# One chain of cross-attention blocks: softmax transposes in 64-row halves, scores three pairs ahead, weights split by GpSimd

## The chip, the cores and the metric

The kernel runs on one core of one Trainium2 chip. The metric is the device time of one execution in microseconds. TensorE is called PE here, its weight loads PEld, VectorE DVE, ScalarE ACT, GpSimd POOL and the queue of SyncE SPq, as in the rows of the profile.

## What is computed

Batch 16, 128 tokens of width 128, and a context of 120 rows of width 96. Four networks follow each other, 22 stages in all: 14 attentions (7 on the tokens themselves with 128 keys, 7 on the context with 120 keys) and 8 feed-forward layers. Cut to one attention and one layer of the last network:

```python
def _heads(t): b, n, _ = t.shape; return t.reshape(b, n, HEADS, DIM_HEAD).transpose(0, 2, 1, 3)
def _mha(q, k, v):
    attn = jax.nn.softmax(jnp.einsum('bhqd,bhkd->bhqk', q, k) * SCALE, axis=-1)
    out = jnp.einsum('bhqk,bhkd->bhqd', attn, v)
    return out.transpose(0, 2, 1, 3).reshape(b, n, h * d)
...
h = _ln(x, ln1_g[i], ln1_b[i]); q, k, v = jnp.split(h @ w_qkv[i], 3, axis=-1)
x = _mha(_heads(q), _heads(k), _heads(v)) @ w_sa_o[i] + b_sa_o[i] + x
h = _ln(x, ln2_g[i], ln2_b[i]); q = h @ w_q[i]; k, v = jnp.split(context @ w_kv[i], 2, axis=-1)
x = _mha(_heads(q), _heads(k), _heads(v)) @ w_ca_o[i] + b_ca_o[i] + x
h = _ln(x, ln3_g[i], ln3_b[i])
x = jax.nn.gelu(h @ w_ff1[i] + b_ff1[i], approximate=False) @ w_ff2[i] + b_ff2[i] + x
```

There are 16 heads of 64 columns, so q, k and v are 1024 wide. The second network alone has 16 heads of 8 columns; its two attentions are called thin, and their heads lie in slots of 32 rows. All arithmetic is float32.

## The kernel before, in words

Every engine runs its own program, and semaphores join them. An attention works through eight groups of two batch rows (`GB = 2`, `NG = 8`). Six of the eight are a loop (`Fori`) of two groups per turn. In a group the 16 heads of each batch row are four quads of four heads, so eight quads (numbered q), taken in four pairs. A pair is worked on in a round. The steps, with the functions and the lines of the profile:

- `chunk_of_qk` (L950 to L952): q and k for two batch rows, 128 of the 1024 columns at a time: eight chunks, four in a thin attention. Each product is three passes over numbers that are split into a high and a low part (`three_passes`: low by high, high by low, high by high). A chunk fills one bank of PSUM, `qk_bank(c)`, which is `qk_ps` for even and `o_ps` for odd chunks, and is copied out to `qkT`: even chunks by ACT (L488), odd ones by DVE (L733).
- `project_v` (L950 to L952 on `y_ps`): values, four pieces of 512 columns per group. DVE (L745) and ACT (L493) take two each to `v_sb`.
- `scores` (L992): for a pair, 16 score blocks; the two quads lie in rows 0 to 63 and 64 to 127 of TensorE's array and write to two banks of `score_ps`. Each float32 product is two records in the trace, so a pair has 16 records.
- `row_max` (L724, DVE), `exponentials` (L503, ACT, four heads one by one with a sum each), `inverse_sum` (L729, DVE), `normalise` (L409, POOL): the softmax of one quad.
- `transpose_probs` (L1001): four 128x128 transposes of one quad into one of two banks, `pT_ps[q % 2]`, one record each; `evacuate_pT` (L509, ACT) copies the bank to `pT`.
- `weigh_values` (L1013): probabilities by values of one pair into `o_ps`, the two quads in two halves of the array's columns; `evacuate_out` (L754, DVE) copies it to `outT`.
- `project_out` (L1027): the output product of one batch row into `y_ps`; `add_y` (L708, DVE) adds it to `xs`. Then come the statistics of the next layer norm, `normalise_rows` (L673), `transpose_rows` (L946, into `qk_ps`) and `take_hT` (L696 to L701) for the group after the next.
- `split_part` (L657, L659, DVE): in each of the six groups of the loop, one sixth of the next attention's weights is split into high and low parts.

The order is written out by hand on every engine. On PE a round is: scores of the pair two ahead (`P = n + 2`), weighing of the pair, transposes of the next pair's first quad, a chunk, transposes of its second quad, another chunk; values and output products lie between, in rounds three and four above all. A wait stands on the instruction that needs it or on one ahead of it in the engine's sequencer, and holds what is queued behind.

## Time and profile before

| | |
|---|---|
| median of three runs | 3147.47 us (3147.02 to 3149.79) |
| the profiled execution | 3149.02 us, its span 3147.2 us |
| mean granted clock of PE | 0.996 of 2.4 GHz |
| busy share of the span | PE 96%, PEld 85%, DVE 69%, ACT 70%, POOL 38% |
| two groups of a full attention on the tokens | 51.4 us |
| two groups of a full attention on the context | 50.7 us |
| two groups of a thin attention | 43.4 us |

A matmul's record begins when it starts to be fed and ends by a model, so records of PE overlap; what a product costs is read from the distance between the starts of equal records, which is called its pitch below. "issue" in a row is a wait that no semaphore explains.

### The profile page before, as it was taken

To read this page: it belongs to the slowest core of one execution; us is meant where nothing else is said; L and a number is where in the kernel's file an instruction comes from. 1 tells how busy PE (TensorE), PEld (TensorE's weight loads), DVE (VectorE), ACT (ScalarE), POOL (GpSimd) and SP (SyncE) were. 2 spreads that over 40 slices of the span, in tenths; PEclk is the share of its full clock that TensorE was granted. 3 is DMA by queue.
4 is the path that set the end of the run, shared out by engine and by line. 5 is a ranking of instruction groups with operands and counts; after the bars stand their busy time and mean duration, and the time that the engine had idled before them with its cause. 6 is when DMAs were issued, how large, how long until landed. Compare 5 with 4: busy or idle time off the path is not lost.

```text
span 3147.2 us, 90565 instructions
## 1 busy us (share of the span) xinstructions
PE 3011.3 (96%) x29824; PEld 2673.2 (85%) x29824; DVE 2171.8 (69%) x5332; ACT 2191.5 (70%) x9028; POOL 1195.8 (38%) x1324
## 2 busy tenths in 40 slices
PE   7999999889899999999999999999899999999998
PEld 6888887777788888888888888888888888888888
DVE  6777767777776777666677666777666776767665
ACT  5777767767767777667777567777577777677775
POOL 2333354434433333443333333333333333333332
PEclk9999999999999999999999999999999999999999
DMA  3000000010000000000000000000000000000000
GB/s 103 0 4 2 0 1 11 0 30 5 17 18 1 21 8 4 21 8 0 21 8 17 8 9 20 8 1 17 16 1 20 8 0 21 11 0 1 1 0 15
DMA packets 39456, 36.21 MB, mean 12 GB/s; under 512 B 13008, under 2 KB 33744, under 8 KB 39088
## 3 DMA queue, kind: packets, MB, share of 16 engines
q1 hardware_dynamic: 39216, 33.14, 3.8%
q8 instruction: 135, 2.21, 0.3%
q14 instruction: 105, 0.86, 0.1%
HBM read 32.09 MB, written 1.05 MB: 11 GB/s over the span
## 4 chain that ended last, share of the span: by engine, by line
PE 62%; ACT 17%; issue 9%; DVE 9%; POOL 2%; DVEq 1%; ACTq 0%; DMA 0%; POOLq 0%; SPq 0%
ACT probs L503 13%; PE y_ps L1027 11%; PE score_ps L992 9%; PE o_ps L1013 8%; PE pT_ps L1001 8%; DVE negmax L724 4%; PE qk_ps L950 3%; PE o_ps L950 3%; PE qk_ps L951 3%; PE qk_ps L952 3%; PE o_ps L951 3%; PE o_ps L952 3%; PE y_ps L950 2%; POOL probs L409 2%; ACT v_sb L493 1%
## 5 line engine op out<-in xcount | busy, mean ns | idle before, releaser
L503 ACT ACTIVATE probs<-score_ps,negmax 128x128 f32<-128x128 f32 (+1 forms) x3584 | 1270.9, 384 | 752.1 <-DVE negmax L724 725.1
L409 POOL TENSOR_TENSOR probs<-probs,rinv 128x480 f32<-128x480 f32 (+1 forms) x896 | 910.9, 1017 | 1685.7 <-DVE rinv L729 1685.7
L503 ACT ACTIVATION_READ_ACCUMULATOR probs<-score_ps,negmax 128x1 f32 x3584 | 810.2, 226 | 0.0
L724 DVE TENSOR_REDUCE negmax<-score_ps 128x4 f32<-128x480 f32 (+1 forms) x896 | 595.0, 666 | 37.0 <-issue 19.1
L1001 PE MATMUL pT_ps<-ident,probs 128*128 128x128 f32 (+1 forms) x3584 | 535.7, 278 | 25.1 <-POOL probs L409 25.0
L992 PE MATMUL score_ps<-qkT 64*128 64x120 f32 (+3 forms) x7168 | 520.3, 284 | 28.6 <-ACT probs L503 18.7
L509 ACT ACTIVATE pT<-pT_ps 120x512 f32<-120x512 f32 (+1 forms) x896 | 529.3, 615 | 22.0 <-PE pT_ps L1001 15.7
L992 PEld LDWEIGHTS score_ps<-qkT 64*128 64x128 f32 (+1 forms) x7168 | 436.3, 187 | 115.9 <-issue 50.6
L1013 PE MATMUL o_ps<-pT,v_sb 120*64 120x128 f32 (+3 forms) x7168 | 489.6, 279 | 7.5 <-ACT pT L509 7.5
L1001 PEld LDWEIGHTS pT_ps<-ident,probs 128*128 128x128 f32 (+1 forms) x3584 | 400.0, 139 | 91.6 <-issue 43.5
L1013 PEld LDWEIGHTS o_ps<-pT,v_sb 120*64 120x64 f32 (+3 forms) x7168 | 379.5, 133 | 61.5 <-ACT pT L509 7.4
L1027 PE MATMUL y_ps<-wo_sb,outT 128*128 128x128 f32 x3328 | 414.5, 277 | 17.2 <-ACT v_sb L493 16.4
L1027 PEld LDWEIGHTS y_ps<-wo_sb,outT 128*128 128x128 f32 x3328 | 389.3, 192 | 35.9 <-issue 35.9
L733 DVE TENSOR_SCALAR qkT<-o_ps 128x512 f32<-128x512 f32 (+1 forms) x402 | 272.9, 679 | 204.7 <-PE o_ps L952 202.9
L754 DVE COPY outT<-o_ps 128x512 f32<-128x512 f32 (+1 forms) x448 | 308.2, 688 | 44.0 <-PE o_ps L1013 38.6
L729 DVE RECIPROCAL rinv<-sums 128x4 f32<-128x4 f32 x896 | 157.0, 175 | 253.9 <-ACT probs L503 249.6
L488 ACT ACTIVATE qkT<-qk_ps 128x496 f32<-128x496 f32 (+1 forms) x396 | 244.5, 617 | 24.5 <-PE qk_ps L952 24.5
L708 DVE TENSOR_TENSOR xs<-y_ps,xs 128x128 f32 (+3 forms) x288 | 92.0, 320 | 179.5 <-PE y_ps L1027 156.0
L950 PE MATMUL o_ps<-h_lo,w_hi 128*128 128x256 f32 x597 | 200.4, 336 | 8.5 <-DVE outT L754 8.2
L950 PE MATMUL qk_ps<-h_lo,w_hi 128*128 128x256 f32 x609 | 195.5, 321 | 9.4 <-ACT qkT L488 5.8
L745 DVE COPY v_sb<-y_ps 120x512 f32<-120x512 f32 (+1 forms) x208 | 143.6, 690 | 42.5 <-PE y_ps L952 41.3
L951 PE MATMUL qk_ps<-h_hi,w_lo 128*128 128x256 f32 x609 | 172.5, 283 | 0.0
(112 smaller groups left out, 4760.4 us busy)
## 6 DMA issues: line engine op xcount, KB each, us to landing
w_raw<-L_xattn_w_qkv SPq DMA_DIRECT2D x12, 512.0 KB, 4.5
w_raw<-L_xattn_w_kv SPq DMA_DIRECT2D x8, 384.0 KB, 5.3
wo_sb<-L_xattn_w_sa_o SPq DMA_DIRECT2D x8, 256.0 KB
w_raw<-L_xattn_w_q SPq DMA_DIRECT2D x4, 512.0 KB, 3.6
wo_sb<-L_xattn_w_ca_o SPq DMA_DIRECT2D x8, 256.0 KB
obias<-out_biases SPq DMA_DIRECT2D x1, 1408.0 KB, 11.9
w_raw<-L_xattn_Wq SPq DMA_DIRECT2D x2, 512.0 KB, 4.6
wo_sb<-L_xattn_Wo SPq DMA_DIRECT2D x4, 256.0 KB
```

The source lines that it names most:

```text
L409: nc.gpsimd.tensor_tensor(p, p, r, ALU.mult).then_inc(probs_ready, 1)
L503: e = nc.scalar.activation(probs[:, q % 4, h, 0:keys], score_bank(q)[:, h, 0:keys], ACT.Exp, bias=negmax[:, q % 4, h:h + 1], accum_out=sum ...
L509: nc.scalar.activation(pT[0:keys, q % 4, :, :], pT_ps[q % 2][0:keys, :, :], ACT.Copy)\
L724: nc.vector.tensor_reduce(negmax[:, q % 4, :], score_bank(q)[:, :, 0:keys], AX.X, ALU.max, negate=True).then_inc(negmax_ready, 1)
L733: nc.vector.tensor_scalar(qkT[:, par, c, 0:GN + GB * a.keys], bank[:, 0:GN + GB * a.keys], a.root_scale, None, ALU.mult).then_inc(odd_qk_r ...
L754: nc.vector.tensor_copy(outT[rows, m // 2, chunks, :], o_ps[rows, :].rearrange("p (c s) -> p c s", c=4)).then_inc(outT_ready, 1)
L950: nc.tensor.matmul(dst, l_hi, r_lo, start=True, stop=False)
L951: nc.tensor.matmul(dst, l_lo, r_hi, start=False, stop=False)
L992: m = nc.tensor.matmul(score_bank(2 * r + odd)[:, h, 0:a.keys], qkT[lo:lo + a.space, par, c, i * S:(i + 1) * S], qkT[lo:lo + a.space, par, ...
L1001: m = nc.tensor.transpose(pT_ps[q % 2][0:keys, h, :], probs[:, q % 4, h, 0:keys], ident[:, :])
L1013: m = nc.tensor.matmul(o_ps[lo:lo + a.space, h * S:(h + 1) * S], v_sb[0:a.keys, par, q // 4, c * 128 + lo:c * 128 + lo + a.space], pT[0:a. ...
L1027: m = nc.tensor.matmul(y_ps[:, 0:D], outT[:, slot, c, :], wo_sb[:, a.slot, c, :], start=(c == 0), stop=(c == a.chunks - 1))
```

## The change

- `transpose_probs` takes a pair at once. Each 128x128 transpose becomes two of 64 rows: the first 64 rows of all eight heads go to bank `pT_ps[0]`, the last 64 to `pT_ps[1]`, in turn. So a pair has 16 transposes with 64 moving columns. Its wait is now an instruction of its own (`hold`, on the new semaphore `pe_held`) and wants both quads. `evacuate_pT` still makes two copies per pair, now one per bank, each in eight pieces of 64 columns.
- On PE a round is: weigh the values of the pair, transpose the next pair, scores of the pair three ahead. Then come the chunks: 0 to 3 in round one, 4 to 7 in round two, over three banks (`qk_ps`, `y_ps`, `o_ps` in turn). Values and output products fill rounds three and four. Values go to `qk_ps` (the last piece to `o_ps`), and the rows of the group after the next to `y_ps`.
- Chunks 0, 3 and 6 are copied out by ACT, 1, 2, 4, 5 and 7 by DVE.
- `split_part` moves from DVE to POOL, between the normalising of quads 7 and 8.
- The start of an attention makes three pairs of scores ahead of the loop instead of two and transposes one pair; the last group before a feed-forward layer has a function of its own, and a plain layer's first four activations move into it on ACT.

```diff
         def qk_bank(c):
-            return (qk_ps, o_ps)[c % 2]
+            return (qk_ps, y_ps, o_ps, qk_ps, y_ps, o_ps, qk_ps, y_ps)[c]
...
             def transpose_probs(Q, q, keys):
-                pe.wait_ge(probs_ready, Q + 1)
-                for h in range(4):
-                    m = nc.tensor.transpose(pT_ps[q % 2][0:keys, h, :], probs[:, q % 4, h, 0:keys], ident[:, :])
-                m.then_inc(pT_in_psum, 1)
+                hold(pe, probs_ready, Q + 2, pe_held)
+                for odd in range(2):
+                    for h in range(4):
+                        for half in range(2):
+                            rows = slice(half * 64, half * 64 + 64)
+                            m = nc.tensor.transpose(halves(pT_ps[half])[0:keys, odd, h, :],
+                                                    probs[rows, q % 4 + odd, h, 0:keys], ident[rows, rows])
+                m.then_inc(pT_in_psum, 2)
...
             def evacuate_pT(Q, q, keys):
-                act.wait_ge(pT_in_psum, Q + 1)
-                nc.scalar.activation(pT[0:keys, q % 4, :, :], pT_ps[q % 2][0:keys, :, :], ACT.Copy)\
-                    .then_inc(pT_ready, 1)
+                act.wait_ge(pT_in_psum, Q + 2)
+                for half in range(2):
+                    nc.scalar.activation(pT[0:keys, q % 4:q % 4 + 2, :, half * 64:half * 64 + 64],
+                                         halves(pT_ps[half])[0:keys, :, :, :], ACT.Copy).then_inc(pT_ready, 1)
...
+                    pe.wait_ge(v_ready, v_after)
+                    weigh_values(a, n, 0, par)
                     transpose_probs(Q + 2, 2, a.keys)
                     scores(a, n + 3, 3, par)
+                    pe.wait_ge(hT_ready, a.stage * NG + g + 2)
+                    qk(0)
+                    pe.wait_ge(y_taken, y_before + 1)
+                    qk(1)
+                    pe.wait_ge(outT_ready, n + 2)
+                    qk(2)
+                    pe.wait_ge(act_qk_ready, act_before + b.qk_count(0))
+                    qk(3)
+                    pe.wait_ge(dve_qk_ready, dve_before + b.qk_count(2))
+                    weigh_values(a, n + 1, 2, par)
                     transpose_probs(Q + 4, 4, a.keys)
+                    pe.wait_ge(act_qk_ready, act_before + b.qk_count(3))
+                    scores(b, n + 4, 4, 1 - par)
+                    if not b.thin:
+                        qk(4)
+                        pe.wait_ge(outT_ready, n + 3)
+                        qk(5)
+                        qk(6)
+                        pe.wait_ge(dve_qk_ready, dve_before + b.qk_count(4))
+                        qk(7)
+                        pe.wait_ge(dve_qk_ready, dve_before + b.qk_count(5))
+                    weigh_values(a, n + 2, 4, par)
                     transpose_probs(Q + 6, 6, a.keys)
+                    scores(b, n + 5, 5, 1 - par)
+                    v(0, qk_ps)
+                    project_out(a, g * GB, n + 2, 0)
+                    v(1, qk_ps)
+                    weigh_values(a, n + 3, 6, par)
+                    transpose_probs(Q + 8, 8, b.keys)
+                    scores(b, n + 6, 6, 1 - par)
...
+                    v(2, qk_ps)
+                    pe.wait_ge(outT_ready, n + 5)
+                    v(3, o_ps)
+                    pe.wait_ge(hT_affine, hT_done)
+                    project_out(a, g * GB + 1, n + 4, 1)
```

PE at the head of the loop of the first attention, before: scores, weighing, and the next pair's two quads of transposes with a chunk between (L992 scores, L1013 weighing, L1001 transposes, L950 to L952 the chunk; "x7" is seven more of the same).

```order
L992 MATMUL score_ps<-qkT 128x128 [waits exp_ready]
L992 MATMUL score_ps<-qkT 128x128 x7
...
L1013 MATMUL o_ps<-pT,v_sb 64x128 [waits odd_qk_ready,v_ready]
L1013 MATMUL o_ps<-pT,v_sb 64x128 x7
...
L1001 MATMUL pT_ps<-ident,probs 128x128 [waits probs_ready]
L1001 MATMUL pT_ps<-ident,probs 128x128 x3
...
L950 MATMUL qk_ps<-h_lo,w_hi 128x256 [waits hT_affine,even_qk_ready,hT_ready]
L951 MATMUL qk_ps<-h_hi,w_lo 128x256
```

PE at the same place now, round one up to the first chunk (L1072 weighing, L1061 transposes, L1047 scores, L1016 the chunk; the ISA rows are instructions of the sequencer).

```order
L1067 ISA [waits v_ready]
L1068 REGISTER_ALU [waits pT_ready]
L1072 MATMUL o_ps<-pT,v_sb 64x128 [waits outT_ready]
L1072 MATMUL o_ps<-pT,v_sb 64x128 x7
...
L1061 MATMUL pT_ps<-ident,probs 128x64 [waits probs_ready]
L1061 MATMUL pT_ps<-ident,probs 128x64 x15
...
L1047 MATMUL score_ps<-qkT 128x128 [waits exp_ready]
L1047 MATMUL score_ps<-qkT 128x128 x7
...
L1016 MATMUL qk_ps<-h_lo,w_hi 128x256 [waits hT_ready]
```

The scores have moved behind the transposes, the transposes are one block of 16 with half the moving columns, and no chunk lies between them. PE now, from the last chunk of round one (chunk 3, in `qk_ps`) to round two's weighing, transposes and scores:

```order
L1016 MATMUL qk_ps<-h_lo,w_hi 128x256 [waits act_qk_ready]
...
L1067 ISA [waits dve_qk_ready]
L1072 MATMUL o_ps<-pT,v_sb 64x128 [waits outT_ready,pT_ready]
L1072 MATMUL o_ps<-pT,v_sb 64x128 x7
...
L1061 MATMUL pT_ps<-ident,probs 128x64 [waits probs_ready]
L1061 MATMUL pT_ps<-ident,probs 128x64 x15
...
L1042 ISA [waits act_qk_ready]
L1047 MATMUL score_ps<-qkT 128x128 [waits exp_ready]
```

The weighing of round two now waits for a copy of DVE (chunk 2, which fills `o_ps`) that is queued there behind two row maxima and chunk 1. POOL in the loop now (L434 normalises a quad, L459 and L461 split a sixth of the weights):

```order
L434 TENSOR_TENSOR probs<-probs,rinv 128x512 [waits rinv_ready]
L459 ISA [waits w_loaded]
L459 COPY w_hi<-w_raw 128x512
...
L461 REGISTER_ALU [waits w_hi_ready]
L461 TENSOR_TENSOR w_lo<-w_raw,w_hi 128x512
...
L434 TENSOR_TENSOR probs<-probs,rinv 128x512 [waits rinv_ready]
```

Before, these two normalising rows stood next to each other but for the add of the output bias, and the split lay on DVE.

## Rows read from the trace of the kernel before

**Rows 1.** The page: busy time of the engines, the chain that ended last, and the transposes.
```profile
PE 3011.3 (96%) x29824; PEld 2673.2 (85%) x29824; DVE 2171.8 (69%) x5332; ACT 2191.5 (70%) x9028; POOL 1195.8 (38%) x1324
...
PE 62%; ACT 17%; issue 9%; DVE 9%; POOL 2%; DVEq 1%; ACTq 0%; DMA 0%; POOLq 0%; SPq 0%
...
L1001 PE MATMUL pT_ps<-ident,probs 128*128 128x128 f32 (+1 forms) x3584 | 535.7, 278 | 25.1 <-POOL probs L409 25.0
```
**Rows 2.** The tile outT on DVE: eight copies and the next, per two groups; tokens, context, thin.
```profile
L754 DVE COPY outT<-o_ps x9: 680/691/692, 1431.7 to 1483.1; 128x512 f32<-128x512 f32 x9
...
L754 DVE COPY outT<-o_ps x9: 680/692/693, 1635.4 to 1686.1; 128x512 f32<-128x512 f32 x9
...
L754 DVE COPY outT<-o_ps x9: 671/673/695, 732.7 to 776.1; 64x512 f32<-64x512 f32 x9
```
**Rows 3.** Busy time (instructions) in one attention each: tokens, context, thin; clock at the end.
```profile
1379.50:1584.50 205.00, 202.39 (x2030) 179.21 (x2028) 141.68 (x329) 148.78 (x624) 76.44 (x80) 1.00 0.03 9
1584.50:1770.00 185.50, 182.76 (x1855) 162.69 (x1855) 130.17 (x311) 136.49 (x582) 67.98 (x73) 1.00 0.04 11
710.90:879.00 168.10, 151.74 (x1594) 127.23 (x1593) 127.21 (x313) 127.09 (x566) 69.22 (x75) 0.99 0.03 9
```
**Rows 4.** Timeline of a group on the tokens: start, length, engine, line, operation, count.
```profile
1500.96 1.09 PE L1013 MATMUL o_ps<-pT,v_sb 128*64 128x128 f32 x16
1501.98 0.19 PEld L950 LDWEIGHTS y_ps<-w_lo,h_hi 128*128 128x128 f32 x1 [0.17 <-issue]
1502.78 1.03 PE L1001 MATMUL pT_ps<-ident,probs 128*128 128x128 f32 x8
1503.99 1.10 ACT L509 ACTIVATE pT<-pT_ps 128x512 f32<-128x512 f32 x2
1504.26 2.02 PE L1027 MATMUL y_ps<-wo_sb,outT 128*128 128x128 f32 x16 [0.23 <-ACT v_sb L493]
1506.21 1.16 PE L992 MATMUL score_ps<-qkT 64*128 64x128 f32 x16
1507.31 1.09 PE L1013 MATMUL o_ps<-pT,v_sb 128*64 128x128 f32 x16
1508.52 0.68 DVE L754 COPY outT<-o_ps 128x512 f32<-128x512 f32 x1
1509.12 0.68 DVE L724 TENSOR_REDUCE negmax<-score_ps 128x4 f32<-128x512 f32 x1
...
1514.71 0.19 PEld L950 LDWEIGHTS qk_ps<-h_lo,w_hi 128*128 128x128 f32 x1
...
1515.43 0.46 PEld L1001 LDWEIGHTS pT_ps<-ident,probs 128*128 128x128 f32 x4
```
**Rows 5.** Five short windows: the first loads of a transpose block, then of a score block.
```profile
1514.32 0.14 PEld L1001 LDWEIGHTS pT_ps<-ident,probs 128*128 128x128 f32 x1 [0.17 <-issue]
...
1514.32 0.20 PEld L1001 LDWEIGHTS pT_ps<-ident,probs 128*128 128x128 f32 x2 [0.17 <-issue]
...
1512.20 0.18 PEld L992 LDWEIGHTS score_ps<-qkT 64*128 64x128 f32 x1
...
1512.20 0.19 PEld L992 LDWEIGHTS score_ps<-qkT 64*128 64x128 f32 x2
...
1512.20 0.30 PEld L992 LDWEIGHTS score_ps<-qkT 64*128 64x128 f32 x4
```
**Rows 6.** Waits of PEld, 1380 to 1584.5 (tokens): total us, times, longest.
```profile
PEld y_ps L1027 <- issue: 3.4, 8, 0.4
PEld qk_ps L950 <- ACT qkT L488: 2.5, 4, 0.7
```
**Rows 7.** Waits of PEld, 711 to 879 (thin).
```profile
PEld pT_ps L1001 <- POOL probs L409: 9.7, 15, 1.1
PEld score_ps L992 <- ACT probs L503: 6.0, 7, 1.7
```
**Rows 8.** Groups of instructions on DVE and POOL, two groups on the tokens, 1431.7 to 1483.1.
```profile
L659 DVE TENSOR_TENSOR w_lo<-w_raw,w_hi x2 | 1.4, 692 | 0.2
...
L657 DVE CAST w_hi<-w_raw x2 | 0.8, 416 | 0.0
...
L409 POOL TENSOR_TENSOR probs<-probs,rinv 128x512 f32<-128x512 f32 x16 | 16.7, 1042 | 31.5 <-DVE rinv L729 31.5
```

More of the change, by code:

```diff
@@ L418, in normalise_first, with split_part, part @@
             def normalise_first(a):
-                for q in range(4):
+                for q in range(6):
                     normalise(a.number * 64 + q, q, a.keys)
+            def split_part(a, matrix, half):
+                hold(pool, w_loaded, (a.number + 1) * (16 * QKV_DMAS), pool_held)
+                cols = slice(half * 512, half * 512 + 512)
+                def part(t):
+                    return t.rearrange("p a n -> p (a n)")
+                raw = part(w_raw[:, bass.ds(matrix, 1), cols])
+                hi = part(w_hi[:, a.slot, bass.ds(matrix, 1), cols])
+                lo = part(w_lo[:, a.slot, bass.ds(matrix, 1), cols])
+                nc.gpsimd.tensor_copy(hi, raw).then_inc(w_hi_ready, 1)
+                pool.wait_ge(w_hi_ready, a.number * W_PARTS + matrix * 2 + half + 1)
+                nc.gpsimd.tensor_tensor(lo, raw, hi, ALU.subtract).then_inc(w_split, 1)
             def attention(a, nxt):
@@ L786, in take_first_group @@
                 row_max(Q + 3, 3, a.keys)
+                if not a.thin:
+                    evacuate_v(a, n + 1, 0, 1, o_ps)
                 take_hT(a.stage, 1, 1)
                 inverse_sum(Q + 2, 2)
+                row_max(Q + 4, 4, a.keys)
+                row_max(Q + 5, 5, a.keys)
+                if not a.thin:
+                    evacuate_v(a, n + 3, 0, 3, o_ps)
                 if between is not None:
@@ L791, in take_first_group, with group @@
                 inverse_sum(Q + 3, 3)
+                inverse_sum(Q + 4, 4)
             def attention(a, nxt):
-                following = next_attention(a, nxt)
-                def group(g, par, pair, last_pair, last, part=None):
+                def group(g, par, pair, last_pair, last):
                     Q = a.number * 64 + g * QUADS
@@ L836, in group, with v, update @@
-                    add_y(a.stage, g * GB, 1)
+                            evacuate_qk(b, g + 1 if b is a else 0, 1 - par, c, qk_bank(c))
+                    def v(i, bank):
+                        if on and not b.thin:
+                            evacuate_v(b, v_after + i, 1 - par, i, bank)
+                    def update(i):
+                        dve.wait_ge(xbias_ready, a.stage * NG + g + 1)
+                        add_y(a.stage, g * GB + i, 1)
+                    evacuate_out(a, n, 0)
@@ L853, in group @@
-                    if on:
+                        qk(4)
+                        qk(5)
+                        if last_pair and not last and isinstance(nxt, FeedForward):
+                            split_w1(nxt)
+                        qk(7)
+                        if crossing:
+                            split_context(two_ahead[1], par)
+                            context_rest(two_ahead[1], par, (nxt if last_pair else a).turn * NG + two_ahead[1])
+                        inverse_sum(Q + 8, 8)
@@ new lines, in group, with last_group @@
+                    v(3, o_ps)
+                    pe.wait_ge(hT_affine, hT_done)
+                    project_out(a, g * GB + 1, n + 4, 1)
+                def last_group(g, par, f, Q, n, y_before, v_after):
+                    pe.wait_ge(v_ready, v_after)
+                    weigh_values(a, n, 0, par)
+                    transpose_probs(Q + 2, 2, a.keys)
+                    scores(a, n + 3, 3, par)
+                    pe.wait_ge(w1_split, f.number + 1)
+                    if not f.gated:
+                        pe.wait_ge(hT_ready, f.stage * NG + 1)
+                        hidden_chunk(f, 0, 0, 0)
+                        hidden_chunk(f, 0, 1, 0)
+                        pe.wait_ge(exp_ready, Q + 6)
+                        hidden_chunk(f, 0, 2, 0)
+                        hidden_chunk(f, 0, 3, 0)
+                    pe.wait_ge(y_taken, y_before + 1)
+                    transpose_rows(f.stage, 1, y_ps)
+                    weigh_values(a, n + 1, 2, par)
+                    transpose_probs(Q + 4, 4, a.keys)
+                    pe.wait_ge(exp_ready, Q + 8)
+                    pe.wait_ge(hT_affine, f.stage * NG + 2)
+                    if not f.gated:
+                        pe.wait_ge(hT_ready, f.stage * NG + 2)
+                        for c in range(FC):
+                            hidden_chunk(f, 1, c, 1)
+                    project_out(a, g * GB, n + 2, 0)
+                    weigh_values(a, n + 2, 4, par)
+                    transpose_probs(Q + 6, 6, a.keys)
+                    if not f.gated:
+                        pe.wait_ge(hid_ready, f.number * 32 + 2)
+                        transpose_rows(f.stage, 2)
+                    weigh_values(a, n + 3, 6, par)
+                    if f.gated:
+                        hidden(f, 0, 0)
+                    project_out(a, g * GB + 1, n + 4, 1)
+                    if f.gated:
+                        transpose_rows(f.stage, 2)
+                        hidden(f, 1, 1)
@@ L1200, in feed_forward @@
             def feed_forward(f, nxt):
-                n = f.attentions * 32
                 def second(g, par):
```

428 lines of the change are left out of this document (188 added, 240 removed).

## The prediction, made before the result was known

> **What bounds the kernel now.** The page was read first: PE is busy for 96% of the span and holds 62% of the chain that ended last [rows 1]. A busy PE is not yet a full one, so the next question was whether it ever waits. The copies of the tile outT, four per group, give the period: two groups last 51.4 us on the tokens, 50.7 us on the context and 43.4 us in a thin attention [rows 2]. In the stretches of whole attentions PE is busy for 202.4 of 205.0 us on the tokens and 182.8 of 185.5 us on the context, while ACT stands at 148.8 and DVE at 141.7 [rows 3]. So in the twelve wide attentions PE's own work sets the time, and what another engine does faster is worth nothing. The thin ones differ: 151.7 of 168.1 us, and the waits there are transposes waiting for POOL's probabilities (9.7 us) and scores waiting for ACT's exponentials (6.0 us) [rows 7].
>
> Then PE's work was priced by pitch in the timeline [rows 4]. A whole transpose: eight in 1.03 us, a record lasts 0.28 us [rows 1], so (1.03 - 0.28) / 7 = 0.107 us each. A whole float32 product of the same 128 columns (L1027): (2.02 - 0.28) / 15 = 0.116 us per record. A score record, which has 64 rows: (1.16 - 0.28) / 15 = 0.059 us, half of that: two records run at once in the two halves of the array's rows. Rows 5 show the same for their loads: two score loads end only 0.01 us after one alone, and the next two begin 0.11 us later. The loads of a transpose block follow at 0.06 us (0.20 - 0.14) [rows 5], well inside the 0.107, so the moving columns set a whole transpose's pitch, not its load.
>
> **The halves.** Removed: 8 whole transposes per pair, 8 x 0.107 = 0.86 us. Added: 16 halves. No row shows a transpose of 64 rows. Below, it costs half the columns with both halves at once: 8 x 0.054 = 0.43 us per pair. Above, each half costs as much as a whole one, one after the other: 16 x 0.107 = 1.71 us. The nearest row is the score block, with the same halves of the array, two banks in turn and the same number of stationary columns, so two halves at once are taken; then the load, 0.06 us, is a little longer than the 0.054 us of columns: 8 x 0.06 = 0.48 us. With 3584 / 8 = 448 pairs [rows 1] the sum is (0.48 - 0.86) x 448 = **-170 us**, with the ends (0.43 - 0.86) x 448 = -193 and (1.71 - 0.86) x 448 = +381.
>
> The Trainium skill (TensorE: Matmul & The Clock Gate, section on LDWEIGHTS) speaks against this: a load's time goes by its columns and not by its rows, so that loading 64 rows takes as long as loading 128. The number of loads per pair doubles from 8 to 16, and if by that rule all 16 had to follow one another at 0.06 us, the block would last 0.96 us and the gain would be gone. This is rival one below.
>
> **The changes of shape.** The array also pauses where its division changes: the first load after a weighing block comes 1.02 us after that block's start (1500.96 to 1501.98), 0.2 us more than 15 pitches of 0.054 [rows 4]. Before, a round has three such changes (whole to scores, scores to weighing, weighing to whole); now it has three as well (whole to weighing, weighing to halves, scores to whole), since halves and scores divide the array alike. This is costed at nothing; if halves and scores did not share a division, a fourth pause of 0.2 us would cost 0.2 x 448 = 90 us.
>
> **Waits in wide groups.** Two waits of the old order go: the output product in round four (3.4 us in eight groups, 0.4 each) and a chunk that waited for ACT's copy of the one before in the same bank (2.5 us, 0.3 per group) [rows 6], together 0.7 us, since the ring now has three banks. One comes: round two's weighing needs `o_ps`, which holds chunk 2 until DVE has copied it. From the start of the weighing in round one: weighing 1.02, transposes 0.50, scores 1.10 (1506.21 to 1507.31), chunks 0.72 each (1514.71 to 1515.43) [rows 4]. Chunk 2's last record ends at about 4.9 us and PE could weigh again at 5.6 us. DVE takes its outT copy at 1.2 (1507.31 to 1508.52), its two row maxima from 2.75 to 3.95 (0.60 apart, 1508.52 to 1509.12), chunk 1 from 4.3 and chunk 2 from 5.0 to 5.7 us. With the signal and the sequencer's waits that are queued behind it, weighing starts 0.2 to 0.5 us late; 0.4 is taken. Five other joints (chunk 3 for ACT's copy of chunk 0, chunk 7 for chunk 4, round three's weighing for chunk 5, the second output product for the shaped rows, the next group for the values) come out 0.1 to 1 us early by the same table. Net -0.3 us; -0.2 is taken for what the table misses, for 90 groups (twelve attentions of eight, less the last groups before six feed-forward layers): **-18 us**, with ends -0.7 x 90 = -63 and, if each of the six joints were 0.3 us late, (1.8 - 0.7) x 90 = +99.
>
> **Thin groups.** Scores three pairs ahead give the chain from scores over exponentials to POOL one more round. The waits of rows 7 are (9.7 + 6.0) / 8 = 2.0 us per group; a thin round two now has no chunks, so ACT's two exponentials and two copies are the longer side there, and 1.6 of the 2.0 are taken, 16 x 1.6 = **-26 us** (ends 0 and -32). ACT, busy for 127.1 / 8 = 15.9 us per group [rows 3], allows it: 21.7 - 1.5 - 1.6 = 18.6.
>
> **What is hidden.** The split on POOL: the nearest rows are 0.69 and 0.42 us for it on DVE and 1.04 us for a normalising of the same 128x512 on POOL [rows 8], so 1.1 to 2.1 us for each of 66 wide and 12 thin groups. POOL waits 31.5 of 51.4 us for DVE's sums, and quad 8 is wanted by PE a round after it can be normalised; the split would have to last over 5 us to show. ACT's copies of the transposes keep their 512 columns (two in 1.10 us, [rows 4]). DVE gains the fifth chunk (0.69) and loses the split (1.1). The new `hold` blocks PE's sequencer until POOL is done with both quads, and weights, scores and chunks behind it wait too; by the table these probabilities are ready about 3 us earlier. Starts and ends of the attentions (eight feed-forward layers) are put at nothing, within 1 us each.
>
> **Sum.** -170 - 18 - 26 = -214 us. The profiled execution took 3149.0 us (span 3147.2), 1.5 us more than the median; 3149.0 - 214 = 2935 us, and 2935 us is also what I give for the median.
>
> **Rivals.**
> *One: the halves take turns.* For it: no row shows two transposes at once. Against it: the pairs of score records and loads. A pair then costs 16 x 0.06 = 0.96 us, (0.96 - 0.86) x 448 = +45, with the other terms -44: 3150 us, no change. By the skill's rule on loads it is this one; the two score loads at once [rows 5] speak for separate loads in the two halves, so it gets 8 in 100.
> *Two: the new joints cost.* The halves run as forecast, but PE is fed by five copies per group that now end just in time. For it: margins of 0.1 us in the table above. At 0.9 us net per wide group and half the thin gain: -170 + 81 - 13 = -102, 3047 us. 18 in 100.
> *Three: slower.* Each half costs a whole transpose's 0.107 us, with nothing at once: +381 - 44 = +337, 3486 us. It decides from a mean distance of 0.060 us between the starts of halves on ((0.86 + 44 / 448) / 16). For it: the array time of a transpose in 64 rows is not in the trace. Against it: every other record with fewer columns costs less. 10 in 100, with milder forms.
>
> **How the numbers follow.** The forecast has 60 in 100, between 2870 and 3000 us; 4 in 100 lie below, if the joints cost nothing. Rival two fills 3000 to 3095. The range 2870 to 3110 leaves out those 4, rival three and most of rival one: 20 in 100. Under 0.2% (6 us) a difference could not be told from none here. Faster: 4 + 60 + 18 + 4 of rival one = 86; the same: 3; slower: 11.
>
> **What would show it.** In the profile after: transposes 0.06 us per pair of halves, a block of 16 in about 0.7 us with its last record's tail; a period of two groups near 48 us on the tokens and 37 us in the thin attentions; PE still the longest engine, 95% or more in wide attentions; a wait of weighing for DVE's copy of a chunk, 0.2 to 0.5 us once per group; POOL's share up by 3 to 6 points with no wait of PE for it. The prediction is wrong if a transpose block lasts 1 us or more, or if PE falls under 92% in a wide attention.

## The result and the profile after

The changed kernel takes 2965.88 us (median of four runs, 2961.12 to 2969.61), the kernel before 3148.02 us in the same comparison: a ratio of 0.942, 95% interval 0.9404 to 0.9436. The profiled execution took 2969.61 us, its span is 2967.8 us, so 179.4 us less than before; 214 us were forecast.

The page of the kernel after: busy time of the engines, the copies out of the transpose banks, and the transposes (compare [rows 1]).

```profile
PE 2831.8 (95%) x33408; PEld 2533.8 (85%) x33408; DVE 2049.2 (69%) x5244; ACT 2202.2 (74%) x8960; POOL 1331.9 (45%) x1480
...
L560 ACT ACTIVATE pT<-pT_ps 120x512 f32<-120x512 f32 (+1 forms) x896 | 490.0, 604 | 197.6 <-PE pT_ps L1061 196.4
...
L1061 PE MATMUL pT_ps<-ident,probs 64*120 64x64 f32 (+1 forms) x7168 | 314.3, 228 | 9.9 <-POOL probs L434 7.0
```

PE is still the longest engine. There are twice as many transposes, and their busy time falls from 535.7 to 314.3 us. ACT's copies now wait 196.4 us for PE, where they hardly waited before: PE is what the others wait for.

The copies of the tile outT on DVE, eight and the next, per two groups: tokens, context, thin (compare [rows 2]; the last two numbers are the first and the last start).

```profile
L804 DVE COPY outT<-o_ps x9: 660/692/693, 903.6 to 951.0; 128x512 f32<-128x512 f32 x9
...
L804 DVE COPY outT<-o_ps x9: 657/692/692, 1092.8 to 1139.7; 128x512 f32<-128x512 f32 x9
...
L804 DVE COPY outT<-o_ps x9: 681/683/695, 541.7 to 580.8; 64x512 f32<-64x512 f32 x9
```

Two groups last 47.4 us on the tokens, 46.9 us on the context and 39.1 us in a thin attention, 4.0, 3.8 and 4.3 us less than before. Busy time in one attention on the tokens and one thin attention (compare [rows 3]):

```profile
1310.40:1501.30 190.90, 188.80 (x2308) 169.67 (x2309) 133.19 (x325) 149.51 (x620) 87.04 (x91) 1.00 0.03 9
478.65:633.90 155.25, 142.63 (x1835) 122.15 (x1836) 105.86 (x272) 134.13 (x568) 83.06 (x87) 0.97 0.01 2
```

PE is busy for 99% of the wide attention and 92% of the thin one. Timeline of PE and its loads, first in a token group, then in a thin group (start, length, engine, line, operation, count):

```profile
931.32 1.09 PE L1072 MATMUL o_ps<-pT,v_sb 128*64 128x128 f32 x16 [0.26 <-DVE qkT L789]
932.34 0.71 PE L1061 MATMUL pT_ps<-ident,probs 64*128 64x64 f32 x16
932.89 1.11 PE L1047 MATMUL score_ps<-qkT 64*128 64x128 f32 x16
...
932.34 0.58 PEld L1061 LDWEIGHTS pT_ps<-ident,probs 64*128 64x128 f32 x16 [0.17 <-issue]
...
546.52 0.72 PE L1061 MATMUL pT_ps<-ident,probs 64*128 64x64 f32 x16
547.17 1.16 PE L1047 MATMUL score_ps<-qkT 32*128 32x128 f32 x16
```

A block of 16 lasts 0.71 us, (0.71 - 0.228) / 15 = 0.032 us from record to record by this row, and the scores follow 0.55 us after its start. In the thin group they follow after 0.65 us: scores there use 32 rows of the array, the halves 64, and the array changes its division once more. Waits of PE's loads in that thin attention, 478.65 to 633.9 (compare [rows 7]):

```profile
PEld score_ps L1047 <- ACT probs L551: 4.5, 6, 0.8
```

The waits for POOL (9.7 us before, in the other thin attention) are gone there; of those for ACT (6.0 us) 4.5 are left. PE itself waits no less for the exponentials than before, as the six inner groups of the first thin attention show (total, times, longest; 520.91 to 653.19 before, then 502.56 to 619.51 after):

```profile
PE score_ps L992 <- ACT probs L503: 2.9, 6, 0.7
```

```profile
PE score_ps L1047 <- ACT probs L551: 3.6, 6, 0.6
```

The steps can be separated by the starts of the groups (all 448 copies of outT, four per group, in both traces). A group counts as inside when it is neither the first behind a feed-forward layer or the start of the program, nor the last ahead of a feed-forward layer or the end. In us:

| starts of groups, profiled executions | before | after | difference | forecast |
|---|---|---|---|---|
| 84 wide groups inside attentions | 2134.2 | 1982.9 | -151.2 | -144.3 |
| 12 thin groups inside attentions | 261.9 | 231.9 | -30.0 | -37.7 |
| the rest: first groups, feed-forward layers, head and tail | 751.2 | 753.0 | +1.8 | -32.0 |

The forecast's column spreads its terms: halves by pairs (84, 12 and 16 of 112 groups), waits by 84 of 90 groups, thin by 12 of 16. The missing time is in the last row, and a little in the thin groups.

### The profile page after: what moved, and what is told of

It reads as the page before. It is cut to its first block, busy times and chain, and to the rows that moved or that the text cites. A ratio compares the mean times of both kernels' runs of the same rounds, so it can differ in the third digit from the quotient of the medians.

```text
span 2967.8 us, 97196 instructions
## 1 busy us (share of the span) xinstructions
PE 2831.8 (95%) x33408; PEld 2533.8 (85%) x33408; DVE 2049.2 (69%) x5244; ACT 2202.2 (74%) x8960; POOL 1331.9 (45%) x1480
## 4 chain that ended last, share of the span: by engine, by line
PE 51%; DVE 4%; issue 2%; ACT 1%; DVEq 0%; ACTq 0%
PE o_ps L1072 9%; PE score_ps L1047 8%; PE y_ps L1085 8%; PE pT_ps L1061 5%; PE qk_ps L1016 3%; PE qk_ps L1018 2%; PE qk_ps L1017 2%; PE y_ps L1016 2%; DVE qkT L789 2%; PE o_ps L1018 2%; PE o_ps L1016 1%; PE o_ps L1017 1%; PE y_ps L1017 1%; PE y_ps L1018 1%; PE y_ps L1280 1%
## 5 line engine op out<-in xcount | busy, mean ns | idle before, releaser
L434 POOL TENSOR_TENSOR probs<-probs,rinv 128x480 f32<-128x480 f32 (+1 forms) x896 | 901.3, 1013 | 1212.1 <-DVE rinv L784 1211.3
L779 DVE TENSOR_REDUCE negmax<-score_ps 128x4 f32<-128x480 f32 (+1 forms) x896 | 569.9, 668 | 226.3 <-PE score_ps L1047 223.5
L560 ACT ACTIVATE pT<-pT_ps 120x512 f32<-120x512 f32 (+1 forms) x896 | 490.0, 604 | 197.6 <-PE pT_ps L1061 196.4
L1072 PE MATMUL o_ps<-pT,v_sb 120*64 120x128 f32 (+3 forms) x7168 | 490.5, 279 | 44.6 <-DVE qkT L789 25.3
L1047 PE MATMUL score_ps<-qkT 64*128 64x120 f32 (+3 forms) x7168 | 507.2, 282 | 18.8 <-ACT probs L551 16.1
L1072 PEld LDWEIGHTS o_ps<-pT,v_sb 120*64 120x64 f32 (+3 forms) x7168 | 382.6, 133 | 132.1 <-issue 89.0
L1047 PEld LDWEIGHTS score_ps<-qkT 64*128 64x128 f32 (+1 forms) x7168 | 443.2, 190 | 29.6 <-ACT probs L551 13.5
L1061 PEld LDWEIGHTS pT_ps<-ident,probs 64*120 64x120 f32 (+1 forms) x7168 | 252.9, 137 | 89.5 <-issue 89.5
L1061 PE MATMUL pT_ps<-ident,probs 64*120 64x64 f32 (+1 forms) x7168 | 314.3, 228 | 9.9 <-POOL probs L434 7.0
L536 ACT ACTIVATE qkT<-qk_ps 128x496 f32<-128x496 f32 (+1 forms) x306 | 180.8, 591 | 129.4 <-PE qk_ps L1018 121.0
L789 DVE TENSOR_SCALAR qkT<-y_ps 128x496 f32<-128x496 f32 (+1 forms) x284 | 192.9, 679 | 80.9 <-PE y_ps L1018 80.4
L422 POOL TENSOR_TENSOR xs<-xs,obias 128x256 f32<-128x256 f32 (+2 forms) x176 | 128.4, 731 | 251.7 <-DVE xhat L721 240.1
L541 ACT ACTIVATE v_sb<-qk_ps 120x512 f32<-120x512 f32 (+1 forms) x208 | 124.9, 600 | 154.1 <-PE qk_ps L1018 154.1
L1016 PE MATMUL qk_ps<-h_lo,w_hi 128*128 128x256 f32 x477 | 149.2, 313 | 2.5 <-DVE h_lo L752 2.1
L789 DVE TENSOR_SCALAR qkT<-o_ps 128x512 f32<-128x512 f32 (+1 forms) x208 | 141.1, 678 | 7.1 <-PE o_ps L1018 4.3
```

What stands on the lines that cost most here:

```text
L434: nc.gpsimd.tensor_tensor(p, p, r, ALU.mult).then_inc(probs_ready, 1)
L536: nc.scalar.activation(qkT[:, par, c, 0:GN + GB * a.keys], bank[:, 0:GN + GB * a.keys], ACT.Copy, scale=a.root_scale).then_inc(act_qk_read ...
L560: nc.scalar.activation(pT[0:keys, q % 4:q % 4 + 2, :, half * 64:half * 64 + 64], halves(pT_ps[half])[0:keys, :, :, :], ACT.Copy).then_inc( ...
L779: nc.vector.tensor_reduce(negmax[:, q % 4, :], score_bank(q)[:, :, 0:keys], AX.X, ALU.max, negate=True).then_inc(negmax_ready, 1)
L789: nc.vector.tensor_scalar(qkT[:, par, c, 0:GN + GB * a.keys], bank[:, 0:GN + GB * a.keys], a.root_scale, None, ALU.mult).then_inc(dve_qk_r ...
L1016: nc.tensor.matmul(dst, l_hi, r_lo, start=True, stop=False)
```

## Experiments

**Whole transposes in the new order.** In `transpose_probs` and `evacuate_pT` of the kernel after:

```diff
-                        for half in range(2):
-                            rows = slice(half * 64, half * 64 + 64)
-                            m = nc.tensor.transpose(halves(pT_ps[half])[0:keys, odd, h, :],
-                                                    probs[rows, q % 4 + odd, h, 0:keys], ident[rows, rows])
+                        m = nc.tensor.transpose(pT_ps[odd][0:keys, h, :], probs[:, q % 4 + odd, h, 0:keys],
+                                                ident[:, :])
```

> The new order with whole 128x128 transposes, eight per pair, each quad in its own bank. If the halves themselves bring the time (two at once, 0.47 us per pair against 0.86), this run loses 0.39 x 448 = 175 us, and up to 0.14 x 448 = 63 us more where a whole transpose and the scores behind it no longer share a division of the array (0.25 us between them in the thin attentions after, 0.11 in the wide ones): 3140 to 3205 us. If the new order alone brought it, no more than 50 us are lost: 2966 to 3016 us.

Measured: 3172.17 us, ratio to before 1.0075 (1.0058 to 1.0091). PE in a token group:

```profile
981.90 1.09 PE L1059 MATMUL pT_ps<-ident,probs 128*128 128x128 f32 x8
982.93 1.16 PE L1047 MATMUL score_ps<-qkT 64*128 64x128 f32 x16
```

The copies of outT in two of its token groups:

```profile
L804 DVE COPY outT<-o_ps x9: 660/692/693, 976.5 to 1028.3; 128x512 f32<-128x512 f32 x9
```

The scores come 1.03 us after the block's start instead of 0.55, and two groups last 51.8 us instead of 47.4: 0.55 us per pair. By the starts of groups the 84 wide ones take 2164.3 us and the 12 thin ones 244.8. So the order alone brings nothing in wide groups; it is a little slower than the old one (2134.2). In thin groups it brings 1.43 us each (261.9 before), and the halves 1.08 (231.9 after). In wide groups the halves are worth more than the 0.38 us per pair of the forecast: the scores start 1.03 us behind a whole block, where eight pitches of 0.107 are 0.86 us. The 0.17 us between are, as an estimate, the change of division, which halves and scores spare there.

**Halves in the old order.** In the kernel before, the pair's 16 halves at the place of the second quad:

```diff
-                pe.wait_ge(probs_ready, Q + 1)
-                for h in range(4):
-                    m = nc.tensor.transpose(pT_ps[q % 2][0:keys, h, :], probs[:, q % 4, h, 0:keys], ident[:, :])
+                if q % 2 == 0:
+                    return
+                hold(pe, probs_ready, Q + 1, pe_held)
...
+                            m = nc.tensor.transpose(halves(pT_ps[half])[0:keys, odd, h, :],
+                                                    probs[rows, q % 4 - 1 + odd, h, 0:keys], ident[rows, rows])
```

> The kernel before with the transposes of a pair as 16 halves, at the place of the second quad, with a chunk on either side. The halves should take 0.39 x 448 = 175 us off; but each block now stands between whole products, which adds two changes of the array's division per pair, at 0.14 to 0.24 us each: +125 to +215 us. By the forecast's terms the sum is 3149 - 175 + 125 to 215 = 3099 to 3189 us, about no change. If a change of division cost nothing, or the order had no part in the gain, it would be 2974 us.

Measured: 3229.65 us, 1.0255 (1.0238 to 1.0272), slower than either theory. PE around one block:

```profile
999.90 0.28 PE L957 MATMUL qk_ps<-h_hi,w_hi 128*128 128x256 f32 x1
1000.11 0.71 PE L1011 MATMUL pT_ps<-ident,probs 64*128 64x64 f32 x16
1000.75 0.39 PE L955 MATMUL o_ps<-h_lo,w_hi 128*128 128x256 f32 x1
```

The transposes on its page:

```profile
L1011 PE MATMUL pT_ps<-ident,probs 64*120 64x64 f32 (+1 forms) x7168 | 315.9, 228 | 59.3 <-POOL probs L413 50.2
```

The block is as short as in the new order, but it starts 0.21 us after the last chunk record (0.12 between chunk records), the chunk comes 0.64 us after the block's start instead of 0.55 for scores, and transposes now wait 50.2 us for POOL (25.0 before); one wait covers two quads now. In four of its wide groups (999.7 to 1104 us) PE also waits 1.8 us for ACT's copies of the values and 1.5 for its copies of chunks, 0.8 per group against 0.2 before (1.7 us in eight groups, 1380 to 1584.5). Its wide groups are 0.71 us longer than before by the starts, so these waits are most of what makes them longer; without them, by this estimate, the halves would still bring nothing here. So neither part gives the gain of the wide groups alone: the order lets the halves stand beside the scores, and the halves make the order pay.

**Halves in turn.** The same 16 halves, the eight of the first 64 rows ahead of the others:

```diff
-                for odd in range(2):
-                    for h in range(4):
-                        for half in range(2):
+                for half in range(2):
+                    for odd in range(2):
+                        for h in range(4):
```

> The changed kernel with the same 16 halves, but first all eight of rows 0 to 63, then all eight of rows 64 to 127. If the gain comes from two halves being fed at once, each now takes the 0.057 to 0.06 us of a load by itself: (0.93 - 0.47) x 448 = +206 us, 3172 us, and the trace shows a pitch of 0.057 to 0.06 us instead of 0.029. If half the moving columns are the gain, or loads in different rows overlap whatever the order, the time stays at 2966 us.

Measured: 3086.4 us, 0.9805 (0.9788 to 0.9821): 120 us slower than the kernel after, between the two theories. PE in one round, and the first loads of the block in a short window:

```profile
961.97 0.83 PE L1061 MATMUL pT_ps<-ident,probs 64*128 64x64 f32 x13
962.59 0.37 PE L1047 MATMUL score_ps<-qkT 64*128 64x128 f32 x1
962.64 0.35 PE L1061 MATMUL pT_ps<-ident,probs 64*128 64x64 f32 x3
962.80 1.14 PE L1047 MATMUL score_ps<-qkT 64*128 64x128 f32 x15
...
961.97 0.39 PEld L1061 LDWEIGHTS pT_ps<-ident,probs 64*128 64x128 f32 x5 [0.17 <-issue]
```

In rows of one half of the array the loads do follow each other singly: five take 0.39 us, (0.39 - 0.14) / 4 = 0.062 us each. But the two halves of the array run apart. Thirteen transposes begin within 0.62 us, more than one by one at 0.062 us could, so those of rows 64 to 127 begin before the others are done; and a score product of rows 0 to 63 begins (962.59) ahead of three transposes (from 962.64) that come before it in the program. So a block costs 0.83 us to the main run of scores instead of 0.55, 0.28 x 448 = 125 us, and not the 206 of strict turns.

**Split of the weights back on DVE.** On DVE, in round two, and no longer on POOL:

```diff
                         qk(7)
+                        if part is not None and following is not None:
+                            split_part(following, part, par)
```

> The changed kernel with the split of the weights back on DVE, behind its copy of chunk 7. The forecast costed the move at nothing, since DVE (33 of 47.6 us per two groups) and POOL (23 of 47.6) both have room: 2966 us, within 6. If the move to POOL was part of the gain because the row maxima and sums no longer wait behind 1.1 us of splitting, this run loses up to 1.1 x 78 groups = 86 us: to 3052 us.

Measured: 2963.95 us, 0.9409 (0.9393 to 0.9425). The same as the kernel after: the move is worth nothing, as it was costed.

**Banks of chunks 1 and 2 changed over.** Round two's weighing writes `o_ps`, and with this edit the chunk in that bank is one chunk older:

```diff
-            return (qk_ps, y_ps, o_ps, qk_ps, y_ps, o_ps, qk_ps, y_ps)[c]
+            return (qk_ps, o_ps, y_ps, qk_ps, y_ps, o_ps, qk_ps, y_ps)[c]
...
-                    pe.wait_ge(dve_qk_ready, dve_before + b.qk_count(2))
+                    pe.wait_ge(dve_qk_ready, dve_before + b.qk_count(1))
                     weigh_values(a, n + 1, 2, par)
...
+                    pe.wait_ge(dve_qk_ready, dve_before + b.qk_count(2))
                     pe.wait_ge(act_qk_ready, act_before + b.qk_count(3))
                     scores(b, n + 4, 4, 1 - par)
```

> The changed kernel with chunk 1 in the third bank and chunk 2 in the second, so that round two's weighing waits for the copy of chunk 1, which is 0.7 us older. If the 0.3 us between chunk 3 and the weighing (0.566 against 0.26 at the other joint) is that wait, about 90 groups gain 0.3 us each: 2966 - 27 = 2939 us. If PE is held at that joint by something else, the time stays within 6 us of 2966.

Measured: 2925.37 us, 0.9288 (0.9272 to 0.9303). It was run again beside the kernel after:

> The kernel chunk_banks once more, since its gain came out at 40 us where the wait that it removes is worth 27: by the wait and what it hides 2925 to 2939 us, 27 to 41 us below the changed kernel of the same call; a gain under 20 us would say that the first comparison was off.

> The changed kernel once more, beside the two others of this call: 2966 us, 2961 to 2970. It tells nothing apart by itself; it gives the distance between the kernels on one chip.

Measured: 2926.78 us, 0.9297 (0.9284 to 0.931), and 2962.80 us, 0.9412 (0.9399 to 0.9424), for the kernel after: 36 us apart. `chunk_banks` is the fastest of this study. Waits of PE in two groups of the kernel after, 902.4 to 951 (total, times, longest), then two groups here:

```profile
PE o_ps L1072 <- DVE qkT L789: 0.5, 2, 0.3
```

```profile
L804 DVE COPY outT<-o_ps x9: 662/691/693, 913.3 to 960.3; 128x512 f32<-128x512 f32 x9
```

The only wait of PE in these groups was 0.25 us once per group, and here it is gone. By the starts of groups the wide ones gain 0.31 us each (84 x 0.31 = 26 us) and the thin ones, which had the same wait, 0.35 (4 us). What lies beyond these 30 us is at the starts, next.

**The same kernel twice.** Both executions of `chunk_banks`, and of the kernel after, have the same groups inside attentions to 0.02 us on the mean; they differ at the starts. Span and mean granted clock of the first and the second `chunk_banks`:

```profile
core 0: 2930.0 us, clock 0.991
```

```profile
core 0: 2922.1 us, clock 0.994
```

The stretch of the first thin attention's start in both, from 12 us ahead of its first copy to the second group (columns as in [rows 3], the clock third from the end):

```profile
462.70:498.30 35.60, 31.51 (x337) 26.34 (x339) 18.57 (x49) 28.38 (x129) 17.82 (x18) 0.76 0.12 16
```

```profile
463.20:496.40 33.20, 28.36 (x337) 23.63 (x339) 18.59 (x49) 28.58 (x130) 17.95 (x18) 0.85 0.13 19
```

The same 337 matmuls take 2.4 us longer where the granted clock is 0.76 of 2.4 GHz instead of 0.85. The clock has two levels here, 1.00 and 0.50, so 2 x (1 - 0.76) x 35.6 = 17.1 us and 2 x (1 - 0.85) x 33.2 = 10.0 us of the stretch ran at 1.2 GHz. That gives an estimate of the cost of a microsecond at the low level: 2.4 / 7.1 = 0.34 us at this place. Over the spans, 2 x (0.009 x 2930 - 0.006 x 2922) = 18 us less at the low level stand against 7.9 us, about 0.45 each.

**Added products at the thin starts.** Where PE waits before the second pair's scores of a thin attention, nine products of 512 columns that nobody reads:

```diff
+                for i in range(9 if a.thin else 0):
+                    nc.tensor.matmul(flat(score_ps[2]), h_hi[:, 0, 0:128], w_hi[:, a.slot, 0, 0:512],
+                                     start=True, stop=True)
                 scores(a, n + 1, 1, 0)
```

> The kernel chunk_banks (2925 us) with nine products that nobody reads added at the start of each of the two thin attentions, where PE waits 2.2 us before the second pair's scores; after that wait the granted clock is 0.50 for 17 and 20 us. If the idle time brings the half clock, it now stays at 1.00 and each of the two starts gains 4 to 7 us: 2911 to 2917 us. If the half clock comes from something else, or costs nothing since PE waits there anyway, the time is 2925 us, or up to 1 us more for the added work.

Measured: 2933.56 us, 0.9312 (0.9296 to 0.9328): no gain. PE at the first thin start, without (`chunk_banks`) and with the products:

```profile
464.23 1.57 PE L1047 MATMUL score_ps<-qkT 32*128 32x128 f32 x16 [2.21 <-ACT probs L551]
...
466.95 1.12 PE L1061 MATMUL pT_ps<-ident,probs 64*128 64x64 f32 x16 [0.54 <-POOL probs L434]
...
468.12 2.08 PE L1047 MATMUL score_ps<-qkT 32*128 32x128 f32 x16
```

```profile
461.52 2.23 PE L1125 MATMUL score_ps<-w_hi,h_hi 128*128 128x512 f32 x9
463.79 1.16 PE L1047 MATMUL score_ps<-qkT 32*128 32x128 f32 x16
...
466.61 0.71 PE L1061 MATMUL pT_ps<-ident,probs 64*128 64x64 f32 x16 [1.29 <-POOL probs L434]
467.52 1.16 PE L1047 MATMUL score_ps<-qkT 32*128 32x128 f32 x16 [0.20 <-ACT probs L551]
```

With the wait filled, scores and transposes run at the full pace (1.16 and 0.71 us instead of 1.57 to 2.08 and 1.12), but PE then waits longer for POOL: the start is paced by the softmax of the first quads. The pace falls one step later (the value product behind these scores lasts 0.67 us instead of 0.50, the next weighing 1.92 instead of 1.09), so filling one wait doesn't keep the clock. The second execution of `chunk_banks` had 10.0 instead of 17.1 us at the low level there without any added product, so this run does not settle what brings it about.

**Starts in another order.** On top of `chunk_banks`, values ahead of the third pair's scores:

```diff
                 transpose_probs(Q, 0, a.keys)
-                scores(a, n + 2, 2, 0)
                 v(2)
                 v(3)
+                scores(a, n + 2, 2, 0)
```

> The kernel chunk_banks (2925 us) with one thing more: at the start of an attention the last two values come ahead of the third pair's scores, which wait 0.5 us for an exponential there, while the loop's first weighing waits 1.0 us for the copy of the last value. If these waits are what the starts lost, about 1 us each in six wide starts and 0.5 in two thin ones goes, and the granted clock falls less behind them: 2915 to 2921 us. If the starts are held by entering the loop or by POOL, it stays within 5 us of 2925.

Measured: 2943.65 us, 0.9343 (0.9328 to 0.9359), 18 us slower. PE at a start on the tokens, then the same place in `chunk_banks`:

```profile
1295.71 1.09 PE L1072 MATMUL o_ps<-pT,v_sb 128*64 128x128 f32 x16 [2.24 <-DVE v_sb L795]
1296.76 1.11 PE L1061 MATMUL pT_ps<-ident,probs 64*128 64x64 f32 x16
1297.65 2.04 PE L1047 MATMUL score_ps<-qkT 64*128 64x128 f32 x16
```

```profile
1291.38 1.09 PE L1072 MATMUL o_ps<-pT,v_sb 128*64 128x128 f32 x16 [1.03 <-DVE v_sb L795]
...
1292.95 1.13 PE L1047 MATMUL score_ps<-qkT 64*128 64x128 f32 x16
```

DVE's copy of the last value stands behind row maxima whose scores now come later; the wait doubles, and behind it blocks run at half pace. The same with the added products:

> Chunk banks, start order and the added products together. If the last two act apart from each other, the sum of their gains: 2901 to 2913 us; if the start order alone already keeps PE busy enough at the thin starts, no more than the better of the two.

Measured: 2936.80 us, 0.932 (0.9304 to 0.9335): 7 us less than `start_order`, with overlapping intervals, and no gain on `chunk_banks`. Then, on `start_order`, DVE's copy ahead of the maxima:

```diff
-                row_max(Q + 4, 4, a.keys)
-                row_max(Q + 5, 5, a.keys)
                 if not a.thin:
                     evacuate_v(a, n + 3, 0, 3, o_ps)
+                row_max(Q + 4, 4, a.keys)
+                row_max(Q + 5, 5, a.keys)
```

> The kernel start_order with DVE's copy of the last value moved ahead of the third pair's row maxima too. In start_order PE's first weighing waited 2.24 us for that copy, against 1.03 in chunk_banks, since it stood behind row maxima whose scores now come later. If that queue was why start_order lost 18 us, the wait falls to 0.5 us or less and the six wide starts gain about 1 us each on chunk_banks, with less half clock behind them: 2915 to 2922 us. If the later scores of the third pair are what costs (their exponentials feed the second round), the time stays at 2935 us or above.

Measured: 2937.03 us, 0.9328 (0.9315 to 0.9341).

```profile
1291.10 1.09 PE L1072 MATMUL o_ps<-pT,v_sb 128*64 128x128 f32 x16 [0.71 <-ACT v_sb L541]
1293.07 0.71 PE L1061 MATMUL pT_ps<-ident,probs 64*128 64x64 f32 x16 [0.88 <-POOL probs L434]
```

The wait falls to 0.71 us, and the next transposes wait 0.88 us for POOL instead. The time is the one expected if the later scores of the third pair are what costs; here too PE can't get ahead of the softmax.

**Statistics of the other rows later, at the very first start.** On DVE, on top of `chunk_banks`:

```diff
-                if between is not None:
-                    between()
                 inverse_sum(Q + 3, 3)
                 inverse_sum(Q + 4, 4)
+                if between is not None:
+                    between()
```

> The kernel chunk_banks (2925 us) with the statistics of the remaining rows, 6.6 us on DVE at the very first start, behind the sums of quads 3 and 4 instead of ahead of them. There PE waits 6.6 us for transposes of quads 2 and 3, and the granted clock is 0.50 for 10 us after it. If DVE's queue is the cause, most of that wait goes and with it part of the half clock: 4 to 9 us less, 2916 to 2921 us. If the statistics are late for the second group then, the wait only moves: 2925 us, within 2.

Measured: 2927.84 us, 0.9293 (0.928 to 0.9306), beside 2926.78 us of `chunk_banks` in the same comparison. PE in the first group of the kernel after, then here:

```profile
43.51 1.12 PE L1061 MATMUL pT_ps<-ident,probs 64*128 64x64 f32 x16 [6.59 <-POOL probs L434]
```

```profile
45.20 0.58 PE L1016 MATMUL o_ps<-h_lo,w_hi 128*128 128x256 f32 x1 [4.62 <-DVE outT L804]
```

The second possibility held: the wait moved from the transposes to chunk 1 (in `o_ps` here), which needs a copy that now stands behind the statistics.

## Why the prediction was right, and where it was not

**The halves** were forecast at 0.48 us per pair instead of 0.86. The block came out at 0.71 us with its tail (0.7 forecast), and whole transposes put back cost 206 us (3172.17 - 2965.88). That is more than the 170 of the term, since in the new order whole transposes need a fourth change of division, which halves and scores spare in the wide attentions by sharing one: in the 84 wide groups 181.4 us were lost (2164.3 - 1982.9) where the term has 127.5, 0.16 us more for each of their 336 pairs. The forecast's count of three changes before and three after fits the wide attentions.

**Rival one** is out: the 16 loads of a block take 0.58 us, not 16 x 0.06 = 0.96. It had the Trainium skill (TensorE: Matmul & The Clock Gate, section on LDWEIGHTS) behind it: a load takes its time by its columns. The trace agrees within one half of the array (0.062 us per load of 64 rows and 128 columns in the run with the halves in turn, 0.06 for 128 rows in [rows 5]). The block is short all the same because two halves load at once. The Trainium skill (the same page, section "Part 3: Packing small matmuls") states that a load overlaps with matmuls in flight where their row groups differ; the trace agrees, with two loads of transposes from 962.59 to 962.79 us beside the score product that begins at 962.59 us in the other half. The same section of the Trainium skill states that matmuls start in program order; the run with the halves in turn differs, with a score product at 962.59 us ahead of transposes at 962.64 us that come before it in the program.

**Rivals two and three** are out too: in steady wide groups PE waits at one of the six new joints, 0.25 us, and a block of 16 halves lasts 0.71 us, not the 1.71 of 16 whole pitches.

**Waits in wide groups** were forecast at -0.2 us net per group, with one new wait of 0.2 to 0.5 us. That wait is there, 0.25 us once per group, and it went with the banks changed over. In all a wide group inside an attention gained 1.80 us, 1.72 were forecast.

**Thin groups** were forecast to gain 1.6 us each from the waits and 1.52 from the halves. They gained 2.50 in all, 0.62 less (two last 39.1 us, 37 were forecast). By the run with whole transposes the halves bring 1.08 us there and the order 1.43, so most of the miss is in the halves. Two steps of the forecast failed. "Halves and scores divide the array alike" is true in the wide attentions, not in the thin ones, where the scores have 32 rows; the forecast had priced that case at 0.2 us per pair and not asked where it holds. The rows show 0.65 instead of 0.55 us from block to scores, 0.1 x 4 = 0.4 us per group. And the waits for ACT's exponentials did not go: PE waits 3.6 us for them in six groups, against 2.9 before, and with whole transposes in the new order it was less (536.38 to 659.37, six groups again):

```profile
PE score_ps L1047 <- ACT probs L551: 1.4, 6, 0.3
```

So part of what the halves take off PE's work in a thin group is spent waiting for ACT, 0.4 us per group by these rows. The two explanations overlap, and the runs don't tell how the missing time divides between them. The wait for chunk 2's copy stands in thin groups too (1.7 us in the same six groups after); the forecast counted it in wide groups alone.

**What was hidden** stayed hidden: the split (0.61 and 1.29 us on POOL in the trace, 1.1 to 2.1 estimated together) and the copies in pieces (0.604 us each on the page). POOL's share rose by 7 points, a little more than the 3 to 6 forecast.

**The step that was mis-sized** is "Starts and ends of the attentions are put at nothing, within 1 us each". The terms counted the 16 groups there at -32 us; measured is +1.8, so about 34 us went. Two parts are seen. The granted clock averages 0.988 instead of 0.996: 2 x 0.012 x 2967.8 = 71 us at the low level instead of 2 x 0.004 x 3147.2 = 25, and 46 us at 0.34 to 0.45 each are an estimated 16 to 21 us. The rest, 13 to 18 us, is waiting in the main, about 10 us of it measured: a start now has three pairs of scores and softmax ahead of the loop, and PE has less work. Summed over the stretches of the table's last row, PE's waits of more than 0.15 us grew from 80.3 to 90.2 us. Those for exponentials grew from 13.9 to 17.6 us, those for DVE's copies of values from nothing to 5.6, and those that no semaphore explains from 2.7 to 8.2 (2.30 and 1.20 us of them end at 1726.05 and 1728.67 us, where a loop begins); those for POOL fell from 13.2 to 7.0. Packets of the instruction queues start at 1725.5, 1726.0, 1726.3 and 1727.8 us, so loading of code may be behind the unexplained ones; that is not shown. The 3 to 8 us that neither part covers stay open too. With whole transposes these stretches take 762.1 us, so the halves bring about 9 us there of the 24 in the term, in one execution each. That the softmax holds PE at a start is shown at two places, by the two runs in which PE's work was filled or moved and a wait came back at POOL; that the waits bring the low clock is likely (in `start_order` a wait of 2.24 us instead of 1.03 at one place has half pace behind it and the other doesn't), but the added products did not show it, and it stays open what decides it at a given start. This part also varies: the changed kernel's second profile has a mean clock of 0.992 and a span of 2958.8 us.

## What to carry to other kernels

Here work that fills only half the array's rows cost about half (0.55 instead of 1.03 us from block to scores) when it was issued in alternation between the halves and stood beside work with the same division. Price a block together with its neighbours, and ask in which stages the neighbours have that shape, and in which another engine is close enough to take the gain back. When PE's steady work shrinks, the starts become a larger part: count them as stages of their own, with the chain that paces them and the clock that PE is granted there. After a re-order, look for the one wait that is left in the steady group; a bank assignment took 30 us out of the steady groups here, 36 in all.

## What the runs showed that was not expected

- The two row halves of the array run apart from each other: a score block's first product overtook three transposes of the other half (962.59 against 962.64 us), and eight halves of one side ahead of eight of the other cost 0.28 us per pair, not 0.46.
- A change of division between whole products and halves costs about 0.09 us on either side of a block (0.21 against 0.12 us ahead of it, 0.64 against 0.55 behind), less than the 0.2 us read before the result.
- In thin groups, where ACT follows PE closely, the halves brought 1.08 us of the 1.52 forecast, and PE's wait for ACT's exponentials went from 1.4 us in six groups with whole transposes to 3.6.
- One kernel's executions differ by 8 to 9 us in span with steady groups equal to 0.02 us; the difference lies at the starts and in the granted clock.
